# Fourteen small parameter loads issued from SyncE's queue instead of ScalarE's

## The diff under test

The 14 loads leave ScalarE's program. SyncE issues them, one directly behind each of the loads of units 14 to 27. The wait for the constants goes with them.

```diff
@@ SyncE's program @@
             for u in range(8, 2 * T):
                 load_unit(u)
+                if u == NS - 1:
+                    sp.wait_ge(consts, 8)
+                if NS <= u < NS + len(params):
+                    dst, src = params[u - NS]
+                    sp.dma_start(dst, src).then_inc(params_in, 16)
             load_weights(0)
@@ ScalarE's program @@
             act.preload_act_table_set("natural_log_exp_and_others")
-            act.wait_ge(consts, 8)
-            for dst, src in params:
-                act.dma_start(dst, src).then_inc(params_in, 16)
             act.wait_ge(consts, 9)
```

## The computation

```python
def _L0_gnn_ref(x, adj, kernel, bias, beta):
    scale = jnp.reciprocal(jnp.sum(adj, axis=1) + beta)
    agg = adj @ x + beta[:, None] * x
    return scale[:, None] * agg @ kernel + bias

def _L1_gnn_ref(z, dist_matrix, W, B):
    msg = z @ W + B
    sens = jnp.exp(-(1.0 / dist_matrix - 1.0) ** 2 / 0.5)
    weights = jnp.where(dist_matrix < 1.0, sens, 0.0)
    return weights @ msg

x = x + _L0_gnn_ref(_layernorm(x), adj, L0_gnn_kernel, L0_gnn_bias, L0_gnn_beta)
x = x + _L0_ffn_ref(_layernorm(x)[None], ...)[0]   # 8 experts, top 2, gelu
x = x + _L1_gnn_ref(_layernorm(x), adj, L1_gnn_W, L1_gnn_B)
x = x + _L1_ffn_ref(_layernorm(x)[None], ...)[0]   # 8 experts, top 2, relu
```

## Where the time went without the edit

| | |
|---|---|
| device time, median of 3 | 925.51 us (923.88 to 927.34) |
| profiled execution: its time / its span | 922.29 us / 920.6 us |
| TensorE busy, share of the span | 718.8 us, 78% |
| VectorE busy | 522.8 us, 57% |
| ScalarE busy | 497.1 us, 54% |
| GpSimd busy | 383.6 us, 42% |
| DMA moved | 203.37 MB, mean 221 GB/s |

### Profiler output for the unedited kernel

One profiled execution on the slowest core, in us unless ns is written; L12 is line 12 of the kernel. 1 busy time (PEld: TensorE's weight loads), 2 busy tenths in 40 slices (PEclk: granted clock), 3 DMA queues, 4 the chain that ended last, 5 costly groups with the idle time before them and its releaser, 6 DMA issues.

```text
span 920.6 us, 10063 instructions
## 1 busy us (share of the span) xinstructions
PE 718.8 (78%) x2720; PEld 426.3 (46%) x2720; DVE 522.8 (57%) x1050; ACT 497.1 (54%) x481; POOL 383.6 (42%) x315
## 2 busy tenths in 40 slices
PE   6992997999989870999869977879998788269700
PEld 2341443554438760886434432345443687158600
DVE  5413754467656520468699998798975345015411
ACT  0005784347595540356799999888798344013200
POOL 2100000218841177565688410020488215775275
PEclk9995998999999995899979989989999899669955
DMA  9993899975874463687748856547831255437622
GB/s 353 418 417 148 300 417 427 423 292 178 298 275 123 128 195 109 180 220 230 266 157 292 298 187 211 182 147 262 289 118 37 87 162 169 137 114 239 215 63 74
DMA packets 84919, 203.37 MB, mean 221 GB/s; under 512 B 13763, under 2 KB 61378, under 8 KB 68610
## 3 DMA queue, kind: packets, MB, share of 16 engines
q1 hardware_dynamic: 58608, 157.07, 48.8%
q0 software_dynamic: 9728, 22.82, 7.5%
q10 hardware_dynamic: 16530, 22.85, 7.3%
HBM read 163.63 MB, written 39.06 MB: 220 GB/s over the span
## 4 chain that ended last, share of the span: by engine, by line
PE 26%; POOL 17%; ACT 15%; issue 11%; DMA 10%; DVE 10%; ACTq 8%; SPq 1%; POOLq 1%; DVEq 0%
PE bank L1169 11%; POOL xs_d L459 10%; ACTq L1072 8%; POOL AG L475 7%; PE bank L1272 6%; ACT slot L1013 5%; ACT slot L1015 5%; PE bank L1284 4%; ACT slot L1027 4%; DMA slot<-in_adj_t 3%; DVE slot L580 2%; DVE slot L585 2%; PE bank L1220 2%; PE bank L1253 2%; DMA w1x<-in_w1b 1%
## 5 line engine op out<-in xcount | busy, mean ns | idle before, releaser
L1169 PE MATMUL bank<-slot,XS 128*128 128x512 f32 x1024 | 469.9, 617 | 41.3 <-DVE slot L568 28.0
L1169 PEld LDWEIGHTS bank<-slot,XS 128*128 128x128 f32 x1024 | 198.6, 198 | 288.4 <-issue 234.7
L1013 ACT ACTIVATE slot<-slot,tiny 128x2048 f32<-128x2048 f32 x64 | 127.6, 1993 | 135.0 <-issue 77.1
L585 DVE SCALAR_TENSOR_TENSOR slot<-slot 128x2048 f32<-128x2048 f32 x64 | 146.4, 2287 | 79.2 <-ACT slot L1015 79.1
L475 POOL DMA_INDIRECT AG<-ys_d,sli x128 | 161.4, 1261 | 68.2 <-issue 37.7
L459 POOL DMA_INDIRECT xs_d<-XNR,sli x128 | 161.4, 1261 | 62.8 <-issue 37.8
L1041 ACT ACTIVATE hT<-bank,b1s 128x256 f32<-128x256 f32 x184 | 77.2, 471 | 149.4 <-PE bank L1272 149.4
L580 DVE SCALAR_TENSOR_TENSOR slot<-slot 128x2048 f32<-128x2048 f32 x64 | 146.1, 2283 | 4.9 <-PE bank L1169 4.9
L418 POOL TENSOR_TENSOR rs<-ve,nhalf 128x4 f32<-128x4 f32 (+1 forms) x29 | 42.8, 1476 | 230.7 <-DVE ve L536 230.6
L1027 ACT ACTIVATE slot<-slot,minus 128x2048 f32<-128x2048 f32 x64 | 127.2, 1988 | 1.4 <-DVE slot L585 1.4
L1015 ACT ACTIVATE slot<-slot 128x2048 f32<-128x2048 f32 x64 | 122.3, 1911 | 2.0
(11 more groups left out here) (104 smaller groups left out, 362.5 us busy)
## 6 DMA issues: line engine op xcount, KB each, us to landing
slot<-in_adj_t SPq DMA_DIRECT2D x105, 1024.0 KB, 6.4
xb<-xs_d ACTq DMA_DIRECT2D x92, 128.0 KB, 3.3
ys_d<-yb SPq DMA_DIRECT2D x92, 128.0 KB, 3.5
sens_d<-slot ACTq DMA_DIRECT2D x10, 1024.0 KB, 9.5
slot<-sens_d SPq DMA_DIRECT2D x10, 1024.0 KB, 4.8
w1x<-in_w1a SPq DMA_DIRECT2D x46, 128.0 KB, 2.8
w1x<-in_w1b SPq DMA_DIRECT2D x46, 128.0 KB, 3.4
xs_d<-hT POOLq DMA_DIRECT2D x2, 2816.0 KB, 27.8
```

The costliest lines, as they stand in the source:

```text
L585: nc.vector.scalar_tensor_tensor(v, v, 2.0, v, ALU.subtract, ALU.mult).then_inc(square, 1)
L1013: nc.scalar.activation(v, v, ACT.Ln, bias=tiny[:, :]).then_inc(logged, 1)
L1169: ins = nc.tensor.matmul(bank[:, 4 * (p % 2) + b, :], XS[:, t, :], slots[s][:, b * BK:(b + 1) * BK], start=i == 0, stop=i == T - 1)
```

## Forecast, written ahead of the run

The prediction took TensorE to bound passes 0 and 1, with DMA a second bound close by. It summed 925.5 - 26 (lost TensorE time regained) + 3 (late data) to about 902 us, range 895 to 912 us, chance of faster 0.94.

## Timing with the edit

The edit saved 1.6% of the run time.

| | before | after |
|---|---|---|
| device time, median | 925.83 us (4 runs, same chip) | 910.87 us (4 runs, 909.33 to 913.85) |
| ratio after / before | | 0.984 (95%: 0.981 to 0.988) |
| span of the profiled execution | 920.6 us | 907.6 us |
| first Ln of ScalarE | 79.19 us | 45.53 us |
| TensorE's fourth row product, in pass 1 (start) | 169.29 us | 158.11 us |

The kernel is about 15 us faster, where some 23 had been forecast; 910.9 us lies near the upper edge of the range (912). In a later run the same pair gave 912.23 and 928.4 us, ratio 0.984 (0.980 to 0.987).

The account below looks back on a forecast made before the run.

Parts of the forecast that it names:

- TensorE is bound except where it starves from 64 to 100 us, because of ScalarE: Passes 0 and 1: TensorE bounds wherever slots are full, 0.431 us a matmul; ScalarE's parameter issues, one 38.97 us, starve it.
- The first Ln starts near 46 us and the first store lands in time for unit 26: Pass 0: Ln 33 us sooner than 79.19 us; first store around 70 us, its slot wanted by unit 26 near 100 us.
- The lost time is 20 us in the first hole and 6 us from 130 to 160 us, 26 us together: TensorE: 37 matmuls in 36 us need 16 us, 56 in 30 us need 24 us; the change regains both losses.
- The parameters cost SyncE little, as its loads are then held by slots and not by issue: SyncE's queue: issuing the moved parameter loads there would cost little; no size given.
- Behind the hole TensorE runs without a break up to the experts: TensorE after the filled hole: no further break up to the experts, and the rest unchanged, only shifted.
- 3 us back for data that comes late: DMA in pass 0, nearly full with loads and stores at 426 GB/s at most: late data takes back 3 us.
- The strongest way to the other side: SyncE's queue: fourteen small transfers, some 2.4 us each, starve TensorE just as long; about 930 us, no separate chance given.

## Looking back

### Why the prediction was right about the gain and wrong about its size

The main cause of the measured gain: in the kernel before, ScalarE stood in the issue of its parameter loads until 79.1 us, so that its first Ln came at 79.19 us and the slots behind it stayed taken; TensorE had 37 matmuls from 64 to 100 us. With the loads gone from ScalarE the first Ln starts at 45.53 us and TensorE has 85. The kernel went from 925.8 to 910.9 us, ratio 0.984 (0.981 to 0.988). What held ScalarE was not the number of loads, and not SyncE's traffic by itself, but two of the loads, which cover 127 partitions: with only these two cut in 112 and 15 partitions, and all loads still issued by ScalarE, the first Ln started at 45.91 us and the kernel took 905.19 us against 922.68, ratio 0.981.

The Trainium skill, in "DMA: Bandwidth & Descriptors", section "Why a DMA increments its semaphore by 16 and not by 1", says that a transfer is spread over the largest number of DMA engines, up to 16, that divides the size of the slowest dimension on both of its sides, and names 127 partitions as a case that runs on one. The traces here agree in effect (22.10 us to issue the load behind such a transfer, 1.44 us behind its pieces of 112 and 15), but have no row for a single DMA engine.

Point by point:

- "TensorE is bound except where it starves from 64 to 100 us, because of ScalarE" was right: the hole closed whole, and TensorE ended the first unit of pass 1 at 125.50 us instead of 147.10, 21.6 us sooner.
- "The first Ln starts near 46 us and the first store lands in time for unit 26" was right: 45.53 us, and no wait of TensorE in that stretch.
- "The lost time is 20 us in the first hole and 6 us from 130 to 160 us, 26 us together" was right as a sum of what TensorE could get back, but not as what this change gets back. With the three obstacles below removed together the kernel took 901.0 us against 928.4, ratio 0.972 (0.968 to 0.976), which is 26 us of 925.8; 20.4 us of lead were there at the end of the first unit of pass 1 and 25.9 at the start of the fourth row product (a row product is a set of short matmuls that stands between the first units of pass 1). The 6 us are a little low: the 56 matmuls counted from 130 to 160 us hold eight short ones, 1.05 us together at full clock, so that about 8 us were lost there (an estimate).
- "The parameters cost SyncE little, as its loads are then held by slots and not by issue" was wrong. In the kernel before SyncE issued a unit every 2.7 us from 24 us on; in the changed kernel the same two transfers held it: the load of unit 15 took 22.10 us to issue and that of unit 17 7.35 us. DMA fell to a mean of 275 GB/s from 44 to 64 us, which cost 7 us of volume. With the two transfers in pieces DMA kept to 394 to 419 GB/s there, and the fourth row product came 4.4 us sooner.
- "Behind the hole TensorE runs without a break up to the experts" was wrong: it stood still for 17.3 us from 125.5 us on.
- "3 us back for data that comes late" is the term that was mis-sized, and with it the claim that the 6 us would be regained. From the 21.6 us of lead at 125.5 us only 11.2 us were left at the fourth row product, where the sum wants 23: the stretch between gave 10.4 us back instead of winning some 3. The old hole had let DMA rest (149 GB/s from 80 to 100 us); once it was filled, DMA was full from 64 us on at about 424 GB/s, and the units behind came late. Three things made the wait, each tried alone on the changed kernel, by how much sooner the fourth row product came: SyncE's held queue (4.4 us), 2.9 MB of zeros that GpSimd writes just then (6.5 us), and VectorE, which waits for the unit four ahead before it evacuates the pass (4.9 us). A second execution of the changed kernel began that product at 157.74 us instead of 158.11, so these leads are good to some 0.4 us.
- The strongest way to the other side, that the small transfers hold SyncE as they had held ScalarE, did happen in part, for two of fourteen; it cost a share of the gain and not the whole, because TensorE had units in hand.
- The time lay inside the range only by about 1 us, and because the range was wide: the steps behind the first hole did not run as the sum had them.

What stays open: alone, two of these three edits moved the fourth row product by 4.4 and 6.5 us and the device time by nothing that can be told from the change (0.983 and 0.984 against 0.984); the third gave 0.982. Each ratio is known to about 0.004, or 3 us, so that an effect of 4 us is at the edge of what these times can tell. The time from the end of pass 1 to pass 2 differed by 5.4 us between two profiled executions of one kernel, and what it does with a lead of that size was not tried. The profiled gain of the change itself was 11.2 us at the end of pass 1 and 13.0 us at the end of the span; the last 2 us were not followed up either.

### What to carry to other kernels

Where an engine sits in the issue of a transfer, look at the shape of the transfers in front of it in that queue before you move any: here two of 127 partitions each held the transfers behind them, for up to 22.10 us in SyncE's queue and 38.97 us in ScalarE's, and cutting them in 112 and 15 gave the whole gain without moving a load. When a hole in one stage is filled, add up what DMA must then move up to the next stage, with everything that other engines send in the same time and with the units that an in-order engine looks ahead; here the hole was worth 21.6 us, and 10.4 of them were given back in the stretch behind it.

### What the runs showed of the hardware that was not expected

- The cost of a transfer of 127 partitions does not show in its own row: its issue took 1.38 us, that of the next load 22.10 us; in the kernel before, `Kx` took 0.52 us, a one-partition load behind it 0.42 us, then `hT` 16.62 us and `Wm` behind that 38.97 us.
- A held queue does not empty DMA at once: with SyncE held from 24.7 to 46.8 us, DMA still moved 420 GB/s from 40 to 44 us and fell to 252 only from 44 us on.
- TensorE's granted clock was 0.50 (the level of 1.2 GHz) from 132 to 140 us in the changed kernel, while it stood still from 125.5 us on, and still 0.50 in the window from 140 to 144 us, in which it began again; it was 1.00 (2.4 GHz) from 148 us. The wait so costs more than its length: the row product and the unit behind it took 2.06 and 4.52 us, where later ones took 1.05 and 3.60.
